# Gated attention and ternary feed-forward block: a new order of the work on five engines, small arithmetic moved off GpSimd, rounding of the second weight moved onto it

### What does this kernel compute?

```python
x = x + tanh(g_xattn) * attention(layernorm(x), ctx, mask)      # softmax(q k^T / 16) k, keys = values = ctx
x = x + tanh(g_ffn) * ffn(layernorm(x))

def bitlinear158(x, w, b):          # w1: 1024x256, w2: 256x1024
    xq = act_quant(rms_norm(x))     # round(127 x / max|x|) per row
    wq = weight_quant(w)            # clip(round(w / mean|w|), -1, 1)
    return einsum('bsd,od->bso', xq, wq) + b

h = silu(bitlinear158(x, w1, b1)); h = gelu(h); h = layer_norm(h, ln_g, ln_b)
ffn = bitlinear158(h, w2, b2)
```

### What does the change do?

Five lists are written anew. The loads begin with w1, and all of x and the biases are asked for ahead of the later contexts. Small sums and products of the statistics move from GpSimd to VectorE and leave one `pow` to each chain; 1/16 is applied in `centre_x`, tanh(g_xattn) in `copy_probs`. Rounding and clipping w2 goes from ScalarE and VectorE to six operations on GpSimd, the centring of x1 for groups 2 and 3 from VectorE to GpSimd. On TensorE the attention of group 3 comes ahead of `inner(6)`, and every `result` behind `inner(15)`. The bias product is as it was. The diff, cut to its core:

```diff
 # SyncE
-            load_x(0, 2, ld_xa)
-            load_ctx(0, 2, ld_ca)
...
+            load_w1()
+            load_x(0)
+            load_w2()
+            load_ctx(0)
+            load_x(1)
+            load_b2()
+            load_x(2)
+            load_x(3)
+            load_ctx(1)
...
+            for t in range(0, 5):
                 turn_q2(t)
             store(0, 2)
+            for t in range(5, 12):
+                turn_q2(t)
             store(2, 4)
-            for t in range(8, 12):
-                turn_q2(t)
...
 # GpSimd
-                pool.tensor_tensor(ve1[:, cols(n)], m_mv[:, cols(n), 1], eps_g[:, :], ALU.add).then_inc(s_pool1, 1)
...
+            def power_x1(n):
+                pool.wait_ge(s_ve1, n + 1)
+                pool.tensor_tensor(f1[:, cols(n)], ve1[:, cols(n)], power_g[:, :], ALU.pow).then_inc(s_f1, 1)
...
+            def centre_x1(n):
+                pool.wait_ge(s_mnm, n + 1)
+                for t in tiles(n):
+                    last = pool.tensor_scalar(x1_c[:, t % RING, :], x_all[:, t, :], m_nm[:, t:t + 1], 1.0, ALU.add, ALU.mult)
+                last.then_inc(s_x1c[n], 1)
+
+            def ternary_w2():
+                pool.wait_ge(s_wunit, 2)
+                for h in range(2):
+                    pool.tensor_scalar(w2_in[:, h, :], w2_in[:, h, :], winv[:, 1:2], ROUND32, ALU.mult, ALU.add)\
+                        .then_inc(s_w2r, 1)
...
+                    pool.tensor_scalar(w2_in[:, h, :], w2_in[:, h, :], ROUND32 + 1.0, ROUND32 - 1.0, ALU.min, ALU.max)\
...
+                    pool.tensor_scalar(w2_q[:, h, :], w2_in[:, h, :], -ROUND32, 1.0, ALU.add, ALU.mult).then_inc(s_w2q, 1)
...
 # ScalarE: silu in runs of 1, 5, 6 and 4 tiles; gelu(4..7) behind silu(11)
+            for t in range(6, 12):
+                silu(t)
+            for t in range(4, 8):
+                gelu(t)
...
 # TensorE
             turn_inverse(2)
+            for t in range(12, 16):
+                turn(t)
+            for t in range(12, 16):
+                scores(t)
             inner(6)
             inner(7)
-            turn(12)
...
-            for t in range(0, 4):
-                result(t)
-            inner(10)
-            inner(11)
+            for t in range(8, 12):
+                inner(t)
             for t in range(12, 16):
                 turn_q1(t)
             turn_inverse(3)
-            inner(12)
-            inner(13)
-            result(4)
-            result(5)
-            inner(14)
-            inner(15)
-            for t in range(6, 12):
+            for t in range(12, 16):
+                inner(t)
+            for t in range(0, 10):
                 result(t)
...
 # VectorE
+            def mean_square(i):
+
+                a, b = BATCHES[i]
+                dve.wait_ge(s_sy, b)
+                dve.tensor_scalar(ms2[:, a:b], sum_y[:, a:b], 1.0 / F, EPS, ALU.mult, ALU.add).then_inc(s_ms2, 1)
...
+            row_max(3)
+            spread(0)
+            norm2(0)
+            norm2(1)
+            weight_rows(3)
+            norm2(2)
+            norm2(3)
+            attended(3)
+            x1_stats(3)
...
-            finish(0)
-            finish(1)
-            scales1(3)
...
+            levels2(2)
+            mean_square(1)
+            finish(0)
+            finish(1)
```

More of the change, by code:

```diff
@@ L47 @@
 LEAST2 = CLIP * EPS ** 0.5
+Q2_ON = ("pool",) * 16
 BATCHES = ((0, 4), (4, 8), (8, 12), (12, 14), (14, 16))
@@ L228, in batch_of, with wait_q2 @@
             return [i for i, (a, b) in enumerate(BATCHES) if a <= t < b][0]
+        def wait_q2(engine, t):
+            engine.wait_ge(s_q2[Q2_ON[t]], Q2_ON[:t + 1].count(Q2_ON[t]))
         def tiles(n):
@@ L237, in ring @@
             return slice(n % 2 * GT, n % 2 * GT + GT)
[L239 to L242, removed]
+        ld_w1, ld_w2 = sem("ld_w1"), sem("ld_w2")
+        ld_x = [sem(f"ld_x{n}") for n in range(4)]
+        ld_c = [sem(f"ld_c{n}") for n in range(4)]
         ld_mask, ld_gates, ld_b1, ld_b2, ld_ln, ld_rows = (sem(s) for s in
@@ L255, in gated_xattn_ffn @@
         s_pt, s_probsT, s_pv, s_den, s_x1 = (sem(s) for s in ("s_pt", "s_probsT", "s_pv", "s_den", "s_x1"))
[L256 to L260, removed]
+        s_mst, s_mmv, s_mnm, s_amax1, s_k1, s_c1, s_q1 = (sem(s) for s in
+            ("s_mst", "s_mmv", "s_mnm", "s_amax1", "s_k1", "s_c1", "s_q1"))
+        s_ve1, s_f1, s_nm1, s_a1, s_inv, s_rp = (sem(s) for s in
+            ("s_ve1", "s_f1", "s_nm1", "s_a1", "s_inv", "s_rp"))
+        s_q1t, s_rt, s_rT, s_res = (sem(s) for s in ("s_q1t", "s_rt", "s_rT", "s_res"))
+        s_x1c, s_qT, s_rpart = ([sem(f"{s}{n}") for n in range(4)] for s in ("s_x1c", "s_qT", "s_rpart"))
         s_z, s_silu, s_gelu, s_nmu, s_sv, s_t, s_y, s_sy, s_amax2 = (sem(s) for s in
@@ L423, in inverse_parts @@
                 pool.wait_ge(s_rp, n * 4 + 4)
-                pool.tensor_tensor(part[:, :, 6:9], bcast(r_rest2[:, cols(n)], PARTS), bcast(zero_g[:, :], PARTS),
-                                   ALU.add).then_inc(s_rpart, 1)
+                pool.tensor_tensor(part[:, :, 6:9], bcast(r_rest2[:, cols(n)]), bcast(zero_g[:, :]), ALU.add).then_inc(s_rpart[n], 1)
+            def centre_x1(n):
[8 more added lines that the diff above has]
+                        .then_inc(s_w2r, 1)
+                for h in range(2):
+                    pool.wait_ge(s_w2r, h + 1)
+                    pool.tensor_scalar(w2_in[:, h, :], w2_in[:, h, :], ROUND32 + 1.0, ROUND32 - 1.0, ALU.min, ALU.max)\
+                        .then_inc(s_w2r, 1)
+                for h in range(2):
+                    pool.wait_ge(s_w2r, h + 3)
+                    pool.tensor_scalar(w2_q[:, h, :], w2_in[:, h, :], -ROUND32, 1.0, ALU.add, ALU.mult).then_inc(s_w2q, 1)
             def residual(n):
-                pool.wait_ge(s_x1c, n + 1)
+                pool.wait_ge(s_x1c[n], 1)
                 if n == 0:
@@ L475, in _ @@
+            power_x(3)
+            gated_b2()
             inverse_parts(1)
+            residual(0)
+            centre_x(3)
+            centre_x1(2)
+            power_x1(2)
+            inverse_parts(2)
             residual(1)
-            centre_x(3)
-            powers_x(3)
-            powers_x1(2)
+            power_h(0)
+            centre_x1(3)
             residual(2)
-            inverse_parts(2)
-            powers_h(0)
+            power_x1(3)
+            residual(3)
+            power_h(1)
@@ L483, in _ @@
+            inverse_parts(3)
             for t in range(0, 4):
                 quantise2(t)
[L485 to L499 removed]
@@ L500, in _ @@
-            powers_h(4)
-            powers_y(3)
-            for t in range(14, 16):
-                quantise2(t)
-            powers_y(4)
+            power_h(2)
+            power_y(0)
+            for t in range(4, 9):
+                quantise2(t)
+            power_h(3)
+            power_h(4)
+            power_y(1)
+            power_y(2)
+            for t in range(9, 16):
+                quantise2(t)
+            power_y(3)
+            power_y(4)
         @block.scalar
@@ L643, in _ @@
             copy_probs(3)
-            square(2)
-            square(3)
+            for t in range(6, 12):
+                silu(t)
+            for t in range(4, 8):
+                gelu(t)
             for t in range(4, 8):
                 variance(t)
-            for t in range(8, 12):
-                silu(t)
-            square(4)
+            square(0)
             for t in range(8, 12):
                 gelu(t)
-            square(5)
+            for t in range(1, 4):
+                square(t)
             for t in range(8, 12):
                 variance(t)
+            silu(12)
+            square(4)
+            square(5)
+            silu(13)
             square(6)
+            silu(14)
+            silu(15)
             square(7)
             for t in range(12, 16):
-                silu(t)
-            square(8)
-            square(9)
+                gelu(t)
             for t in range(12, 16):
-                gelu(t)
-            square(10)
-            for t in range(12, 14):
                 variance(t)
-            square(11)
-            for t in range(14, 16):
-                variance(t)
-            for t in range(12, 16):
+            for t in range(8, 16):
                 square(t)
@@ L804, in result @@
                 last.then_inc(s_o, 1)
-            pe.wait_ge(s_const, 16)
+            pe.wait_ge(s_const, 9)
             pe.wait_ge(s_ident, 3)
-            turn(0)
-            turn(1)
             weight_sums(0)
-            scores(0)
-            turn(2)
-            scores(1)
-            turn(3)
-            scores(2)
-            scores(3)
-            turn_w1()
+            for t in range(0, 4):
+                turn(t)
+            for t in range(0, 4):
+                scores(t)
             weight_sums(1)
             turn(4)
-            turn(5)
+            turn_w1()
             for t in range(0, 4):
                 turn_probs(t)
```

(196 more changed lines are left out.)

334 lines of the change are left out of this document (133 added, 201 removed).

### Where does the old version spend its time?

The page is one execution under the profiler, slowest core; times in us unless marked ns, Lnnn a source line. Parts: engine busy times, 40 slices in busy tenths (PEclk is TensorE's granted clock), DMA queues, the critical chain, the costliest instruction groups (busy, mean ns, idle before and its releaser), DMA issues.

```text
span 188.2 us, 1983 instructions
## 1 busy us (share of the span) xinstructions
PE 118.4 (63%) x534; PEld 65.0 (35%) x540; DVE 132.4 (70%) x272; ACT 112.3 (60%) x189; POOL 90.5 (48%) x163
## 2 busy tenths in 40 slices
PE   0059995397979721999989369810679505933093
PEld 0048773164534210168236132200313203512082
DVE  1407589829883899992355964899949899765954
ACT  2066993103789995268989902698955999122200
POOL 6294505673295569107202349005970049959340
PEclk9999999559999955555555858975555765585569
DMA  3993398000600000002900000000770007800113
GB/s 97 324 384 118 104 259 311 4 0 0 113 0 3 0 0 0 0 0 49 174 0 2 0 3 0 2 0 13 138 183 0 0 0 135 185 18 0 57 56 111
DMA packets 23420, 13.38 MB, mean 71 GB/s; under 512 B 15593, under 2 KB 22897, under 8 KB 23410
## 3 DMA queue, kind: packets, MB, share of 16 engines
q1 hardware_dynamic: 22960, 13.13, 25.9%
q10 hardware_dynamic: 450, 0.14, 0.5%
HBM read 7.48 MB, written 2.10 MB: 51 GB/s over the span
## 4 chain that ended last, share of the span: by engine, by line
POOL 23%; PE 23%; issue 21%; DVE 19%; DMA 4%; ACT 4%; SPq 4%; DVEq 0%; POOLq 0%; ACTq 0%
POOL q L449 8%; PE ps_z L770 5%; DMA x_all<-in_x_dram 4%; PE ps_z L771 3%; SPq L290 3%; ACT hg L571 2%; DVE q L996 2%; PE ps_f L739 2%; DVE amax L970 2%; PE ps_f L729 2%; DVE x_st L915 2%; POOL rstd_h L443 2%; DVE x_all L949 2%; POOL rrms L460 2%; PE ps_f L717 1%
## 5 line engine op out<-in xcount | busy, mean ns | idle before, releaser
L449 POOL TENSOR_SCALAR q<-hy,c 128x1024 f16<-128x1024 f32 x16 | 23.0, 1437 | 39.5 <-DVE c L1045 38.5
L800 PE MATMUL ps_o<-w2T,q2T 128*128 128x256 bf16 x56 | 12.5, 400 | 31.3 <-DMA q2T<-q 19.1
L566 ACT ACTIVATE hg<-ps_z,a 128x1024 f32<-128x1024 f32 x16 | 17.5, 1112 | 21.1 <-PE ps_z L771 21.0
L1025 DVE SCALAR_TENSOR_TENSOR hy<-hg,nmu,lng 128x1024 f32<-128x1024 f32 x16 | 26.4, 1692 | 0.4
L770 PE MATMUL ps_z<-w1T,qT 128*128 128x512 bf16 x58 | 22.6, 469 | 4.0 <-DVE rT L1009 1.0
L1031 DVE SCALAR_TENSOR_TENSOR hy<-hy,rstd_h,lnb 128x1024 f32<-128x1024 f32 x16 | 19.9, 1276 | 6.2 <-POOL rstd_h L443 6.2
L591 ACT ACTIVATE junk<-hy 128x1024 bf16<-128x1024 f32 x16 | 16.7, 1048 | 12.2 <-DVE hy L1031 12.1
L800 PEld LDWEIGHTS ps_o<-w2T,q2T 128*128 128x128 f16 x56 | 7.1, 137 | 35.4 <-DMA q2T<-q 19.7
L1036 DVE TENSOR_REDUCE amax<-hy 128x1 f32<-128x1024 f32 x16 | 18.7, 1207 | 0.0
L585 ACT ACTIVATE junk<-hg,nmu 128x1024 bf16<-128x1024 f32 x16 | 18.2, 1138 | 0.8 <-DVE nmu L1014 0.8
L571 ACT ACTIVATE hg<-hg 128x1024 f32<-128x1024 f32 x16 | 16.7, 1045 | 0.0
(11 more groups left out here) (157 smaller groups left out, 273.0 us busy)
## 6 DMA issues: line engine op xcount, KB each, us to landing
hy<-in_L_ffn_w_dram SPq DMA_DIRECT2D x2, 1024.0 KB, 9.5
out_dram<-x_all SPq DMA_DIRECT2D x8, 256.0 KB, 2.3
x_all<-in_x_dram SPq DMA_DIRECT2D x3, 512.0 KB, 9.9
ctx_all<-in_ctx_dram SPq DMA_DIRECT2D x3, 512.0 KB, 10.7
x_all<-in_x_dram SPq DMA_DIRECT2D x2, 256.0 KB, 3.8
ctx_all<-in_ctx_dram SPq DMA_DIRECT2D x2, 256.0 KB, 5.3
lng<-in_L_ffn_ln_g_dram SPq DMA_DIRECT2D x1, 512.0 KB, 7.0
lnb<-in_L_ffn_ln_b_dram SPq DMA_DIRECT2D x1, 512.0 KB, 7.8
```

The costliest lines, as they stand in the source:

```text
L449: pool.tensor_scalar(q2[:, t % QR, :], hy[:, t % RING, :], c2[:, t:t + 1], MAGIC, ALU.mult, ALU.add)\
L566: act.activation(hg[:, t % RING, :], ps_z[:, 2 * zb:2 * zb + 2, :].rearrange("p b f -> p (b f)"), ACT.Silu, scale=a1[:, t:t + 1]).then_inc ...
L800: last = pe.matmul(to, q2T[:, t % QR, k, :], w2T[:, k, :], start=(k == 0), stop=(t >= BY_PE and k == FC - 1))
L1025: dve.scalar_tensor_tensor(out=hy[:, t % RING, :], in0=hg[:, t % RING, :], scalar=nmu[:, t:t + 1], in1=lng[:, :], op0=ALU.add, op1=ALU.mul ...
```

### How fast was the old version?

| | before |
|---|---|
| median of 3 runs | 192.98 us (192.09 to 194.61) |
| profiled execution, its own time | 190.24 us |
| its span | 188.2 us |
| mean granted TensorE clock | 0.719 |
| busy: VectorE (DVE) | 132.4 us (70%) |
| busy: TensorE (PE) | 118.4 us (63%) |
| busy: ScalarE (ACT) | 112.3 us (60%) |
| busy: GpSimd (POOL) | 90.5 us (48%) |

### Did it help?

Run time went down by 13.3%.

| | before | after |
|---|---|---|
| median | 192.53 us (189.7 to 194.61) | 166.87 us (164.37 to 167.08) |
| profiled execution, its span | 190.24 us, 188.2 us | 166.99 us, 165.2 us |
| mean granted TensorE clock | 0.719 | 0.762 |

Four runs of each; the ratio is 0.867, with a 95% interval of 0.832 to 0.903. All four lie within 2.8 us.

The account below looks back on a forecast made before the run. Order of the lists bounds before, VectorE after: row maximum at 81 us plus about 82 us gives 163 us; store and idle make the span 175 us, run overhead of 2 to 3 us makes 177 us, range 168 to 188 us.

Parts of the forecast that it names:

- The direction: Whole kernel: faster by over 2% with chance 0.86, within 2% with 0.08, slower with 0.06.
- Which wait the order takes away: Last attention group: transposes and scores ahead of two inner products bring the last row maximum to about 81 us, 9 us earlier.
- ScalarE's wait of 8.19 us before the silu of tile 10: ScalarE, until 116.11 us: first products of tiles 10 and 11 had to follow the last attention group's values.
- VectorE's busy time behind the row maximum: VectorE to the end: about 73 us, plus 9.9 us for eight operations, less 1.2 us of centring, about 82 us.
- Idle time and store, 11.5 to 14.5 us: End of kernel: 2.5 us for the last store plus half of VectorE's roughly 24 us idle, 9 to 12 us.
- What a run takes beyond its span, 2 to 3 us: Whole run: 2 to 3 us added to the span of 175 us, giving 177 us.
- GpSimd's shorter chains and moved work, little by themselves: GpSimd: shorter chains save some 16 us busy, ternary work and centring give back 13; little of it on the path.
- Earlier loads, at most 3 us: Loads at the start: asking for them earlier brings at most 3 us.
- The way to the slower side: Second products wait for the last inner product, eight quotients (11.5 us) follow it: about 199 us; chance of slower 0.06.
- the ring: Ring of four: makes GpSimd's quantising of tiles 8 to 15 wait for the last inner product too, in the slower case.

### Why the prediction missed the size

The main cause of the measured 26 us is the new order of the five lists taken together. With the new lists and the old placement of the arithmetic the kernel took 167.06 us, as much as the full change (166.87 us); with the old lists and the new placement it took 196.38 us beside 193.77 us for the kernel before, 1.9% slower (0.6 to 3.2%). The direction was forecast rightly; the size was not (177 us, range 168 to 188 us). Two steps failed: the moment of the last row maximum, and VectorE's work behind it.

- **Which wait the order takes away: right place, wrong reason.** The prediction had the last row maximum of the attention 9 us earlier, at 81 us, because its transposes and scores stand ahead of two inner products. In the kernel before, these two products took 5.6 us (75.45 to 81.05 us), so their place could give that much at most. The row maximum came 15.7 us earlier, at 74.53 us, and not for that reason: with only these two inner products put back in front, it came another 2.0 us earlier, at 72.51 us, and the kernel took 161.23 us, some 5 us less than the full change. The row maximum came early because its predecessors did. VectorE's row maximum of group 2 stood 5.6 us earlier (52.19 to 46.55 us), and its copy of the quotients of group 2, which with the copy of the inverse scales frees the banks for the last group, 12.5 us earlier (74.03 to 61.52 us), as it no longer stands behind the mean and four norms of tiles 0 to 3. The inverse scales gain by the same place: GpSimd's five small steps for them took 5.1 us beside these norms, with TensorE waiting 5.31 us, and take 1.4 us ahead of them. In the old kernel this place alone gave 185.01 us beside 193.77 us, with the row maximum 2.6 us and the group's values 5.5 us earlier; undoing it in the new kernel moved the row maximum back by 8.8 us and cost about 4 us.
- **ScalarE's wait of 8.19 us before the silu of tile 10: misread.** The prediction put it down to the attention of the last group. The trace of the kernel before shows four second products and a 4.87 us wait for VectorE between that attention and the inner product in question. In the old lists, moving all second products out of there, and VectorE's finishes of tiles 0 to 7 to later places, brought the silu 4.3 us earlier and the time to 194.41 us beside 191.13 us, 2.5% slower. TensorE then waited 10.10 us for the first of the finishes: a wait that is removed in one list is met again in the next.
- **VectorE's busy time behind the row maximum: a term of about 82 us, measured 77.8 us.** The sum carried the old durations over. The first norm had cost 1692 ns on average because half of them ran beside GpSimd's quotients; it now costs 1274 ns, 6.7 us less for 16, all of it behind the row maximum, while other work there came out some 3 us above the sum. The new order is what keeps the two apart: with the order alone the norm took 1272 ns, with the moved arithmetic alone 1693 ns. By itself the shorter norm is no gain, though: with only the powers put ahead of the quotients in the old GpSimd list it took 1294 ns, and the kernel 194.18 us beside 191.7 us. Letting the quotients of four tiles run beside the second norms in the new kernel stretched the stage to the end by 2.5 us.
- **Idle time and store, 11.5 to 14.5 us: right.** 90.67 us less 77.84 us leaves 12.8 us. (VectorE's idle time behind the row maximum of the kernel before was 25.2 us, not the 24 us that were halved.)
- **What a run takes beyond its span, 2 to 3 us:** 1.8 us.
- **GpSimd's shorter chains and moved work, little by themselves: right.** With the full change GpSimd's busy time fell from 90.5 to 82.6 us, 5.0 us of it in the quotients; the 2.9 us left are near the forecast 3 us (16 saved, 13 given back). The new lists without the moves took the same time (167.06 us), and in the old lists the moves even lost 2.6 us.
- **Earlier loads, at most 3 us: in keeping with the trace.** The first row maximum stands 1.9 us earlier (20.44 to 18.56 us); this was not tried alone.
- **The way to the slower side, all second products and eight quotients added behind the last inner product: did not come about.** The first second product starts at 126.41 us, as the last inner product ends, 39 us ahead of the end. The quotient of tile 8 waits for its level, not for the ring. VectorE was busy meanwhile, 33.8 of these 38.8 us.

In sum the row maximum was placed 6.5 us too late and the work behind it taken 4 us too long, and these two make up the miss of 10 us. What stays open: the shares of the single lists. VectorE's place of the group 2 copies is worth 4 to 9 us; what brought the row maximum of group 2 its 5.6 us was not tried alone; the powers ahead of the quotients and the second products behind the inner products each lost time when put alone into the old lists, and the two were not tried together. TensorE's granted clock differs too: on average 0.762 with the full change and 0.719 in the kernel before, 0.784 with the group 2 copies alone put forward. How much of the time is the clock's was not separated from the rest.

### What carries over to other kernels?

When lists of several engines are written anew, price the whole stretch from the first stage that moves, not the one wait that the diff points at, and name every instruction between a wait and the one blamed for it before blaming it. A duration from the old trace holds only for the old neighbours: where two engines slow one another, new neighbours change the work itself. Parts of a new order may each lose time alone, so a trial of one part judges that part in its surroundings only.

### What did the runs show of the hardware?

**VectorE and GpSimd stop one another in some pairs.** Four quotients on GpSimd (128x1024, one input) took 8.51 us beside VectorE's operations with two tensor inputs, and 4.76 us beside its row maxima. The four norm2 took 7.37 us in place of 4.86 us. This is what the Trainium skill states, in "SBUF — State Buffer", section "Who interferes with whom": a VectorE instruction with two SBUF inputs contends with a GpSimd instruction that reads SBUF, and `tensor_reduce` on trn2 never does; the trace agrees on both. Both sides pay, then, not one alone: 15.9 us of busy time against 9.6 us for the two groups of four.

**The loss reaches tiny operations.** In the new kernel four of the five 128x4 and 128x12 steps of the last group's inverse scales ran beside VectorE's norm2 and took 1.12 to 1.21 us each; away from it they took 0.20 to 0.22 us. GpSimd's timeline of the new kernel:

```profile
60.03 0.20 POOL L414 TENSOR_TENSOR r_rest<-inv_a,r_part 128x4 f32<-128x4 f32 x1
60.32 0.21 POOL L416 TENSOR_TENSOR r_part<-r_rest,zero_g 128x12 bf16<-128x12 f32 x1
...
107.98 1.12 POOL L414 TENSOR_TENSOR r_rest<-inv_a,r_part 128x4 f32<-128x4 f32 x1
109.17 1.13 POOL L416 TENSOR_TENSOR r_part<-r_rest,zero_g 128x12 bf16<-128x12 f32 x1
```

A chain of five such steps took 1.4 us at 60 us and 5.1 us at 108 us, where TensorE was waiting for it (11.02 us in all, most of it before the chain began).

**A wait of TensorE can cost more than its length.** In the new kernel TensorE's granted clock was 0.94 from 60 to 67.4 us, the stretch that ends with 3.53 us without work, and 0.50 from 67.4 to 82 us, the lower of its two levels (1.2 and 2.4 GHz); two inner products took 5.6 us there. With these two products ahead of the wait, which then was 1.14 us, the clock was 1.00 up to 67.7 us and 0.89 from there to 75.4 us, and they took 3.4 us. The two kernels differ in nothing but the place of these products.
